# The opening of two expert layers moved into the cross attention ahead of them, whose token loop is written out

**Profiler page.** How to read it: one execution, slowest core, us unless ns; L and a number is a source line. 1 busy time by engine, 2 the same in 40 slices (tenths; PEclk the granted TensorE clock), 3 DMA queues, 4 the chain that set the end, 5 groups by cost and what they waited for, 6 DMA issues and landing times. The chain is left out here.

```text
span 2017.4 us, 29913 instructions
## 1 busy us (share of the span) xinstructions
PE 1724.1 (85%) x9382; PEld 1320.1 (65%) x9382; DVE 1312.9 (65%) x3587; ACT 840.9 (42%) x2024; POOL 316.3 (16%) x324
## 2 busy tenths in 40 slices
PE   5278883479859999889994999998999999959998
PEld 2166662358636665688883666665799999946664
DVE  6968723578755563457775666765688888855553
ACT  3755643232234453455554333322433333335543
POOL 4766641100010000024443000000000000020000
PEclk9588896689979999899996999999999999979999
DMA  3000000000159977100006565461000000031111
GB/s 103 1 12 1 1 1 2 13 0 0 44 131 153 160 151 131 39 1 0 0 0 186 114 149 97 95 147 61 1 1 0 0 0 0 0 116 39 41 41 38
DMA packets 58243, 104.29 MB, mean 52 GB/s; under 512 B 9247, under 2 KB 13447, under 8 KB 58152
## 3 DMA queue, kind: packets, MB, share of 16 engines
q1 hardware_dynamic: 56872, 101.61, 22.7%
q10 hardware_dynamic: 1280, 1.59, 0.3%
HBM read 100.75 MB, written 2.42 MB: 51 GB/s over the span
## 5 line engine op out<-in xcount | busy, mean ns | idle before, releaser
L487 PE MATMUL L_ffn_ps_acc<-L_ffn_hidden,L_ffn_down 128*128 128x512 f32 x792 | 408.2, 599 | 16.3 <-ACT L_ffn_hidden L545 7.7
L261 PE MATMUL L_ffn_ps_h<-L_ffn_x_high,L_ffn_up_high 128*128 128x512 f32 x528 | 366.2, 694 | 0.0
L1149 ACT ACTIVATE L_xattn_prob<-L_xattn_ps_s,L_xattn_less 128x154 f32<-128x154 f32 (+1 forms) x394 | 199.6, 515 | 296.8 <-DVE L_xattn_share L1191 212.0
L1115 PE MATMUL L_xattn_ps_o<-L_xattn_values,L_xattn_probT 128*128 128x128 f32 (+3 forms) x1920 | 245.8, 275 | 0.0
L1115 PEld LDWEIGHTS L_xattn_ps_o<-L_xattn_values,L_xattn_probT 128*128 128x128 f32 (+1 forms) x1920 | 229.5, 192 | 0.0
L1179 DVE TENSOR_REDUCE L_xattn_less<-L_xattn_ps_s 128x1 f32<-128x616 f32 (+1 forms) x198 | 158.0, 798 | 94.8 <-PE L_xattn_ps_s L263 94.8
L262 PE MATMUL L_ffn_ps_h<-L_ffn_x_low,L_ffn_up_high 128*128 128x512 f32 x528 | 212.1, 402 | 0.0
L263 PE MATMUL L_ffn_ps_h<-L_ffn_x_high,L_ffn_up_low 128*128 128x512 f32 x528 | 211.3, 400 | 0.0
L487 PEld LDWEIGHTS L_ffn_ps_acc<-L_ffn_hidden,L_ffn_down 128*128 128x128 f32 x792 | 147.7, 191 | 55.3 <-issue 24.4
L261 PEld LDWEIGHTS L_ffn_ps_h<-L_ffn_x_high,L_ffn_up_high 128*128 128x128 f32 x528 | 102.5, 194 | 101.6 <-issue 83.2
L262 PEld LDWEIGHTS L_ffn_ps_h<-L_ffn_x_low,L_ffn_up_high 128*128 128x128 f32 x528 | 102.3, 194 | 98.4 <-issue 91.6
(11 more groups left out here) (445 smaller groups left out, 3247.9 us busy)
## 6 DMA issues: line engine op xcount, KB each, us to landing
L_ffn_share<-L_ffn_shares SPq DMA_DIRECT2D x128, 512.0 KB, 14.1
L_ffn_up<-L_ffn_ups SPq DMA_DIRECT2D x16, 512.0 KB, 6.2
L_ffn_share<-L_ffn_shares SPq DMA_DIRECT2D x32, 256.0 KB, 3.7
L_ffn_down<-L_ffn_downs SPq DMA_DIRECT2D x8, 512.0 KB, 7.9
L_ffn_down<-L_ffn_downs SPq DMA_DIRECT2D x8, 256.0 KB, 5.9
l_cos<-dft_cos SPq DMA_DIRECT2D x1, 1024.0 KB, 6.5
l_sin<-dft_sin SPq DMA_DIRECT2D x1, 1024.0 KB, 8.4
L_ffn_shares<-L_ffn_share_T ACTq DMA_DIRECT2D x8, 128.0 KB, 2.3
```

The costliest lines, as they stand in the source:

```text
L261: pe.matmul(out, w_high, x_high, start=True, stop=False)
L487: pe.matmul(ps_acc[:], down[:, c, :], hidden[:, n % HIDDEN, :], start=(c == 0), stop=(c == N - 1 and kind != "gelu")).then_inc(hid_used, 1)
L1115: mm = pe.matmul(ps_o[:, 0:DIM], probT[0:rows, k % 2, c, :], v, start=(G == 1 or u == 0) and c == 0, stop=(G == 1 or u == U - 1) and c == ...
L1149: ins = nc.scalar.activation(out, scores, ACT.Exp, bias=less[:, k % 2, g:g + 1], accum_out=total[:, k % 2, g:g + 1])
```

**Starting point.**

| | before |
|---|---|
| median of 3 runs, us | 2011.47 |
| profiled execution's own time, us | 2019.13 |
| its span in the trace, us | 2017.4 |
| mean granted TensorE clock | 0.926 |
| busy: PE, DVE, ACT, POOL | 85%, 65%, 42%, 16% |
| 885 to 1050 (loop of layer 2): PE, DVE busy of each 15 us | 13.1 to 14.0, 11.0 to 12.1 |
| 1065 to 1080 and 1080 to 1095: PE busy of 15 us, granted clock | 8.06, 0.62 and 6.43, 0.58 |
| 1500 to 1600 (loop of layer 3): PE, DVE busy of 100 us | 100.00, 81.15 |
| 1775 to 1790: PE busy of 15 us, granted clock | 3.09, 0.51 |

**Task.**

```python
x = x + tanh(g_xattn[2]) * L2_xattn(layernorm(x), ctx_768, ...)   # 16 heads of 64
x = x + tanh(g_ffn[2])   * L2_ffn(layernorm(x), ...)
x = x + tanh(g_xattn[3]) * L3_xattn(layernorm(x), ctx_768, ...)   # 8 heads of 128, keys of all 4 batches
x = x + tanh(g_ffn[3])   * L3_ffn(layernorm(x), ...)

def L2_ffn(h):                        # 64 experts of 64, 8 picked, one shared expert
    affinity = sigmoid(h @ router_w)
    top_scores, top_idx = top_k(affinity, 8)
    top_w = top_scores / (sum(top_scores) + 1e-9)
    routed = sum_e  (silu(h @ gate[e]) * (h @ up[e]) * top_w[e]) @ down[e]
    return routed + (silu(h @ shared_gate) * (h @ shared_up)) @ shared_down

def L3_ffn(h):                        # 8 experts of 512, 2 picked
    probs = softmax(h @ Wg + bg); topk_probs = top_k(probs, 2) / sum
    return sum_e weight[e] * (gelu(h @ W1[e] + b1[e]) @ W2[e] + b2[e])
```

**Change tried.** Layers 2 and 3 get an object Opening that owns the buffers and semaphores of the expert layer's first block. It is made ahead of the attention. In the attention's token loop, after the first 16 units in layer 2 and the first 32 in layer 3 (the first block's four tiles), it does the norm, the turn, the logits, the routing and the shares of that block, a part in each unit. Early in the same loop its first group of weights (in layer 2 the shared expert, in layer 3 eight units) is loaded, cast and split. The sigmoid is an exponential, an addition and a reciprocal in that place. The token loop is written out, with constant addresses and counts, and the copy of a tile ahead of its cast is left out. In the expert layer the first block then starts with its products; later groups of weights are cast between the units, each some units ahead of its use. The shares of the first block are read back during the loop, two of four ring slots in layer 2 and all four in layer 3. Layer 1 keeps the old expert layer as moe1.

```diff
+class Opening:
+    def fetch(self, sp, a):
+        sp.dma_start(self.router[:], ...).then_inc(self.router_in, 16)
...
+        sp.dma_start(self.up[:], a[p + "_ups"][:, 0:self.up.shape[1]]).then_inc(self.up_in, 16)
+        sp.dma_start(self.down[:]..., a[p + "_downs"][:, 0:self.count * DIM]).then_inc(self.down_in, 16)
+    def spread_shares(self, sp):
+        sp.wait_ge(self.share_kept, 1)
+        sp.dma_start(self.share_dram[:, 0:BLOCK], self.shareT[:, 0, :]).then_inc(self.share_out[0], 16)
+        sp.wait_ge(self.share_out[0], 16)
+        for q in range(self.slots):
+            self.load_share(sp, 0, q)
+    def split_weights(self, pool):
+        pool.wait_ge(self.up_cast, 1)
+        pool.tensor_tensor(self.up_low[:], self.up[:], self.up_high[:], ALU.subtract).then_inc(self.up_split, 1)
+    def cast_weights(self, act):
+        act.wait_ge(self.up_in, 16)
+        self.nc.scalar.activation(self.up_high[:], self.up[:], ACT.Copy).then_inc(self.up_cast, 1)
+    def turn_tile(self, pe, j, bank):
+        pe.wait_ge(self.normed, j + 1)
+        mm = pe.transpose(bank[:, PART:2 * PART], self.m.xn[:, j, :], self.m.ident[:])
+    def keep_tile(self, dve, j, bank):
+        self.made.did(dve.tensor_copy(self.m.xt[:, j * PART:(j + 1) * PART], bank[:, PART:2 * PART]))
+    def turn_logits(self, pe, bank):
+        for j in range(PER_BLOCK):
+            mm = pe.matmul(self.logits_in(bank)[:, j, :], self.m.xt[:, j * PART:(j + 1) * PART], self.router[:], start=True, stop=True)
+    def sigmoid(self, dve):
+        if self.kind != "gelu":
+            dve.wait_ge(self.exp_done, 1)
+            self.step(dve.tensor_scalar(self.score[:], self.score[:], 1.0, None, ALU.add))
+            dve.reciprocal(self.score[:], self.score[:]).then_inc(self.score_ready, 1)
...  (norm_stats, norm_apply, split_x, rank_pairs, best_eight, over_total, route: as in moe before)

 def attention_tokens(...)
+            @block.sync
+            def _(sp):
+                o.fetch(sp, a)
+                o.spread_shares(sp)
...  PE, ahead of the transposes of unit n
+                    late = n - 1 - FREE
+                    if 4 <= late <= 7:
+                        o.turn_tile(pe, late - 4, ps_b)
+                    if late == 9:
+                        o.turn_logits(pe, ps_b)
+                    if COLUMNS <= late <= COLUMNS + 1:
+                        o.turn_columns(pe, late - COLUMNS, ps_b)
...
-                with pe.Fori(0, TURNS) as it:
-                    for k in range(UNITS):
-                        pe.wait_ge(prob_ready, it * UNITS + k + 2)
-                        scores(it, k + 3)
-                        turned(it, k + 1)
-                        weighted(it, k)
+                for n in range(TOTAL):
+                    if n + 3 < TOTAL:
+                        pe.wait_ge(prob_ready, n + 2)
+                    scores(n + 3)
+                    turned(n + 1)
+                    weighted(n)
...  ScalarE
+                for n in range(TOTAL):
+                    exponentials(n + 2)
+                    late = n - FREE
+                    if n == 4:
+                        o.cast_weights(act)
+                    if late == 1:
+                        o.root(act)
+                    if late == 10:
+                        o.exponential(act)
...  VectorE
-                def fetch(tile, half):
-                    dve.tensor_scalar(tile_x[:, half, :], m.xt[:, bass.ds(tile * PART, PART)], 1.0, None, ALU.mult).then_inc(fetched, 1)
-                    dve.wait_ge(fetched, tile + 1)
-                    dve.tensor_copy(x_high[:, half, :], tile_x[:, half, :]).then_inc(high_ready, 1)
+                def fetch(tile):
+                    rows = m.xt[:, tile * PART:(tile + 1) * PART]
+                    dve.tensor_copy(x_high[:, tile % 2, :], rows).then_inc(high_ready, 1)
...
+                    late = n - FREE
+                    if late == 0:
+                        dve.wait_ge(x_added, FREE if G == 1 else PER_BLOCK)
+                        o.norm_stats(dve, 0)
+                    if late == 2:
+                        o.norm_apply(dve, 0)
+                    if late == 10:
+                        o.split_x(dve, 0)
+                    if late == 12:
+                        o.sigmoid(dve)
+                    if 13 <= late < 13 + o.parts and (o.kind != "gelu" or late > 13):
+                        o.route(dve, 0, late - 13, None)
...  GpSimd
+                if G > 1:
+                    scale(0)
+                    for n in range(TOTAL):
+                        scale(n + 1)
+                        if n == 6:
+                            o.split_weights(pool)
+                else:
+                    o.split_weights(pool)

 def moe(nc, m, a, mix, o):
...  SyncE: groups of weights from 1 on; shares of block 0 only from slot o.slots on
+                    if g == 0:
+                        continue
...
+                        if t == 0 and q < o.slots:
+                            continue
...  PE
-                turn_norm(0)
-                turn_logits(0)
-                for n in range(AHEAD if S else 0):
-                    hidden_products(n)
-                turn_shares(0)
-                for n in range(0 if S else AHEAD):
+                for n in range(AHEAD):
                     hidden_products(n)
...  ScalarE
-                cast_weights(0)
-                root(0)
-                keep_norm(0)
-                for g in range(1, len(GROUPS) // 2):
-                    cast_weights(g)
-                scores(0)
                 for n in range(S):
                     unit(n)
-                for g in range(max(len(GROUPS) // 2, 1), len(GROUPS)):
-                    cast_weights(g)
-                keep_shares(0)
+                cast_weights(1)
                 for n in range(S, UNITS):
                     t, c = divmod(n, N)
+                    for g in range(2, len(GROUPS)):
+                        if t == 0 and c == max(GROUPS[g - 1][0] - 4, S):
+                            cast_weights(g)
...  VectorE
-                norm_stats(0)
-                norm_apply(0)
-                split_x(0)
-                for part in range(12):
-                    route(0, part)
```

More of the change, by code:

```diff
@@ L298, in moe, with weight, down @@
         sem = lambda n: m.semaphore(nc, f"{p}_{n}")
[L299 to L314, removed]
+        FIRST = GROUPS[0][1]
+        rest_high, rest_low = sb("up_high", [DIM, (N - FIRST) * UPS * PART], FP32R), sb("up_low", [DIM, (N - FIRST) * UPS * PART], FP32R)
+        up = sb("up", [DIM, 4 * 1024])
+        rest_down = sb("down", [PART, N - FIRST, DIM])
+        def weight(c, u):
+            n = (c if c < FIRST else c - FIRST) * UPS + u
+            return tuple(v[:, n * PART:(n + 1) * PART] for v in ((o.up_high, o.up_low) if c < FIRST else (rest_high, rest_low)))
+        def down(c):
+            return o.down[:, c, :] if c < FIRST else rest_down[:, c - FIRST, :]
+        in_group = lambda v, g: v[:, (GROUPS[g][0] - FIRST) * UPS * PART:(GROUPS[g][0] - FIRST + GROUPS[g][1]) * UPS * PART]
+        raw_group = lambda g: up[:, (g - 1) % 4 * 1024:(g - 1) % 4 * 1024 + 1024]
+        if o.slots < SHARE_RING:
+            o.more_shares = sb("share_rest", [PART, SHARE_RING - o.slots, 1 if kind == "gelu" else 4, BLOCK])
+        o.x_high.append(sb("x_high_odd", [DIM, BLOCK], FP32R))
+        o.x_low.append(sb("x_low_odd", [DIM, BLOCK], FP32R))
+        share_dram, shareT, x_high, x_low = o.share_dram, o.shareT, o.x_high, o.x_low
         middle = sb("middle", [PART, MIDDLE, BLOCK])
@@ L365, in wait_shares @@
                 eng.wait_ge(share_in[ring], (16 if kind == "gelu" else 32) * (turn + 1))
-            return share[:, ring, 0 if kind == "gelu" else j % 4, :]
+            return o.slot(ring)[:, 0 if kind == "gelu" else j % 4, :]
         with nc.Block() as block:
@@ L370, in _ @@
             def _(sp):
[L371 to L375, removed]
+                if kind == "gelu":
                     sp.dma_start(bias_up[:], a[p + "_b1"]).then_inc(bias_in, 16)
@@ L392, in _ @@
                                        before * (32 if kind == "relu2" else N) + (0 if kind == "relu2" else S) + 4 * place + 4)
[L393 to L399, removed]
+                        o.load_share(sp, t, q)
             @block.gpsimd
             def _(pool):
[L403 to L408, removed]
+                for g in range(1, len(GROUPS)):
                     pool.wait_ge(up_cast, g + 1)
-                    pool.tensor_tensor(in_group(up_low, g), raw_group(g), in_group(up_high, g), ALU.subtract).then_inc(up_split, 1)
+                    pool.tensor_tensor(in_group(rest_low, g), raw_group(g), in_group(rest_high, g), ALU.subtract).then_inc(up_split, 1)
             @block.tensor
@@ L481, in _ @@
                         turn_shares(t + 1)
-                    if t == 0 and c == GROUPS[mix.group_of(c)][0]:
+                    if t == 0 and c == 0:
+                        pe.wait_ge(o.down_in, 16)
```

(121 more changed lines are left out.)

1033 lines of the change are left out of this document (768 added, 265 removed).

**Outcome.** The kernel now needs 2.8% less time.

The changed kernel takes 1955.63 us, the median of four runs (1954.04 to 1956.82). The kernel before took 2012.53 us beside it (four runs, 2010.36 to 2013.83). The ratio is 0.9718, with an interval of 0.9701 to 0.9735: 56.9 us gained, where 23 were forecast.

A forecast was written before the change was run, and what follows sets the result against it. Token loops were taken as bound by TensorE, the expert layers' openings by a serial chain. 25 + 21 + 5 - 13 - 6 - 9 = 23 us gained, 2011.5 - 23 = 1988 us, range 1970 to 2006.

The forecast's parts named there:

- The opening: Starts of expert layers 2 and 3: serial chain leaves the path, first products come sooner, 25 and 21 us gained.
- The loop's form: Token loops of layers 2 and 3: leaving out the tile copy gives some 5 us.
- The work laced into the loops: Token loops: routing little hidden, table switches and new TensorE work cost 13 us in layer 2, 6 in layer 3.
- Later weights split beside the running products: Both expert layers: casting and splitting later weights overlaps running products, multiplies lengthened beside GpSimd, 9 us lost.
- The rival: Written-out loops: instruction fetching holds TensorE 0.4 us in each of 192 units, 77 us, about 2065; slower given 0.09.

**Why the forecast had the direction right and the size wrong.**

**The measured outcome has two causes of nearly the same size.** The kernel gained 56.9 us (ratio 0.9718). With only the written-out loops, and the opening left in the expert layer, it took 1991.31 us, 0.9870 of the kernel before: 26 us. The rest, 0.9718 over 0.9870, is 0.985 or 31 us, and is the opening moved into the loop, with the later weights cast between the units.

**The opening, forecast 25 + 21 us of shortened chain: right.** The product that TensorE reached 41.3 us after layer 2's attention is reached after 16.1 us, 25.2 less. In layer 3 it is 9.3 instead of 31.5 us, 22.2 less. The chain of norm, routing and shares that held TensorE there is gone from the path; what is left in layer 2 is a wait of 5.53 us for the second group of weights, as the forecast had it. The granted clock gained as well. Behind layer 2's attention, with TensorE busy 8.06, 6.43 and 8.31 of 15 us, it was 0.62, 0.58 and 0.77 in three stretches before (1065 to 1110), means of its levels 1.00 and 0.50; after, it is 0.77 in one (1050 to 1065) and then 1.00.

**The loop's form, forecast "some 5 us" for the copy left out and nothing for the writing out: this is the step that failed.** It measured 26 us (23 to 29). The forecast took both loops for bound by TensorE, with units 2.51 us apart. In layer 2 that held for three units of four (2.51 to 2.56); the fourth, with a fetch, took 3.70 us, and TensorE was busy for only 13.1 to 14.0 of 15 us. The forecast saw that a fetch held TensorE 0.96 us, with a cast of 1.23 us "lengthened by GpSimd", but priced the missing copy as a bit of work saved. It didn't ask what the order of starts would be afterwards. In layer 2's loop each reciprocal on VectorE releases a scaling of 1.21 us on GpSimd, and VectorE's fetch of a later tile (copy, cast, subtraction) stands right behind the reciprocal. A cast or subtraction that starts while the scaling runs, 0.06 us or more behind its start, lasts until 0.09 to 0.15 us after the scaling's end. Started sooner, it takes 0.2 or 0.3 us, and the scaling pays at most 0.16 us. Starts after the reciprocal, in us (negative: before it), in brackets how long the operation took; one fetch of each run:

| | copy | cast | subtraction | GpSimd | unit with a fetch |
|---|---|---|---|---|---|
| before | 0.09 (0.20) | 0.32 (1.23) | 1.58 (0.29) | 0.25 (1.21) | 3.70 |
| before, copy left out | none | 0.09 (0.20) | 0.32 (1.29) | 0.25 (1.21) | 3.43 |
| loops written out, no copy | none | 0.09 (0.20) | 0.32 (0.29) | 0.31 (1.37) | 2.71 |
| the whole change | none | 0.09 (0.20) | 0.32 (0.29) | 0.31 (1.37) | 2.70 |
| the change, copy put back | 0.09 (0.20) | 0.32 (0.23) | 0.58 (1.18) | 0.32 (1.30) | 3.65 |
| the change, copy put back ahead of the reciprocal | -0.13 (0.22) | 0.12 (0.23) | 0.38 (1.30) | 0.32 (1.21) | 3.70 |
| before, whole fetch ahead of the reciprocal | -0.72 (0.22) | -0.47 (0.23) | -0.21 (0.29) | 0.25 (1.21) | 3.28 |

Leaving out the copy alone took the kernel from 2016.17 to 2006.49 us (0.9948), and only passed the collision on from the cast to the subtraction. Putting the copy back into the changed kernel gave 1972.64 us (0.9778), a loss of 12 us, and putting it one instruction earlier, ahead of the reciprocal, didn't help (0.9792): the subtraction was then 0.06 us late. Writing out and leaving out the copy were both needed: the first let GpSimd start 0.06 us later, the second let the subtraction come 0.26 us sooner, and together the subtraction was no longer late. Fourteen fetches at 3.70 less 2.71 us are 13.9 us of the 18.5 that layer 2's loop gained in the traces (188.05 to 169.59). The order as such was shown with one swap of two calls in the kernel before, the whole fetch ahead of the reciprocal: cast and subtraction took 0.23 and 0.29 us with the copy still there, and the kernel gained 8 us (0.9962). It gained no more because the scaling then started late and held TensorE 0.56 us.

The rest in layer 2 is the written-out loop's lack of work past the end. The hardware loop fetched two tiles more than there are, 18 instead of 16, and each of these collided too: two units at 3.70 instead of 2.52 us are 2.4 us. It also ran the scores of three more units than there are, 67 instead of 64 in layer 2 and 131 instead of 128 in layer 3; that leaves 2.2 us of the 18.5. Layer 3, in whose loop GpSimd scales nothing, gained 5 us from the new form (330.63 to 325.57): 3 when the copy alone was left out (327.57; its units with a fetch fell from 2.69 to 2.51 us, the length of the others), and 2 with the tail.

The Trainium skill, page "SBUF — State Buffer", section "Who interferes with whom", says that VectorE and GpSimd share a pair of ports held as an exclusive lock for a whole instruction, that casts and operations with two inputs in SBUF can need it, and that whoever issues first gets it. The traces agree where the starts lie apart: 1.23 and 1.29 us for a cast and a subtraction that started 0.07 us behind the scaling, 0.20 for a cast that started ahead of it. Where the subtraction and the scaling start within 0.01 us of each other, the trace can't tell who issued first; there the scaling was the one to pay, 1.37 instead of 1.21 us, which is less than the whole 0.29 us of the subtraction.

**The work laced into the loops, forecast 13 + 6 us lost: twice what it cost.** The loops with that work take 174.84 and 330.00 us, without it 169.59 and 325.57: 9.7 us. The forecast carried over the price of the drawn-out fetch (0.96 us of TensorE's time for a cast of 1.23) and took little of the routing to be hidden. VectorE got 13.7 us of new work in layer 2's loop and 9.8 in layer 3's, and the loops grew by 5.3 and 4.4 us, so more than half fell into time that VectorE had free. Not all did: in 15 us with the routing laced in VectorE was busy 14.05 and TensorE 13.73, ahead of it 11.27 and 15.00. And 1.7 of layer 3's 4.4 us are a single cast that met GpSimd's split of the first weights.

**Later weights split beside the running products, forecast 9 us lost: some 2 by difference.** The forecast rested on a multiply that took 2.46 us beside GpSimd's splitting. The chains of 25.2 and 22.2 us reached the expert layers' whole times as 26.2 and 18.9; no run takes the splitting apart from the rest. Single multiplies there were still long, one 2.60 us in layer 2 and one 2.86 in layer 3, but VectorE had the slack: in the 15 us around the first it was busy 10.99, and TensorE 15.00.

**The rival, a stall for fetching the written-out instructions (2065 us): it did not occur.** With only the loops written out, units without a fetch take 2.51 to 2.56 us in layer 2 and 2.51 to 2.53 in layer 3, as they did in the hardware loop, and in the changed kernel TensorE is busy 100.00 of 100 us in layer 3's loop. Instruction packets read rose from 42 to 70 on one queue and from 49 to 65 on another.

The forecast fell 34 us short: 21 are the loop's form, and the two costs put too high by 9 and 7 us make up the rest and a little more. By the stages of the traces the gain is 25.2 + 22.2 - 9.7 - 2.3 + 23.5 (both loops: 188.05 less 169.59 and 330.63 less 325.57) or 59 us, where 2.3 is itself a difference of these stages; 4.6 us more lie outside them, 3.0 of these ahead of layer 2. The traces differ by 63.6 us; 56.9 were timed.

Left open: why GpSimd starts its scaling 0.31 us after the reciprocal in the written-out program and 0.25 in the hardware loop. In the hardware loop's programs it is 0.24 to 0.26 for all 65 scalings. In the written-out ones it is 0.24 to 0.26 for the first two, which wait for the reciprocal alone, and 0.30 to 0.32 (once 0.60) for those after them, which first wait for TensorE's transposes. So the delay doesn't come with every instruction of a written-out program, but no run takes the waits apart.

**What to carry to other kernels.**

Where VectorE and GpSimd both work from SBUF, read the start times of the two and not the durations alone: an operation that is long because it started 0.07 us too late isn't cured by shortening it, but by what starts first. When an operation is removed, write down which operation stands in its place when the other engine starts, and price that one. In a loop written out by hand, count also the work past the end that the hardware loop did.

**What the runs showed of the hardware.**

The margin of such a meeting of VectorE and GpSimd is small. A subtraction that started 0.06 or 0.07 us after GpSimd's scaling took 1.30 and 1.29 us; one that started 0.01 us after it by the trace took 0.29, and the scaling 1.37. With the copy put back into the changed kernel, a cast recorded as starting together with the scaling took 0.23, and the scaling 1.30. What lies between 0.01 and 0.06 us no run shows.

In each kernel that had an operation of layer 2's fetch drawn out it was one operation, the first to start behind GpSimd: 1.23 us as a cast, 1.18 to 1.30 as a subtraction. In the changed kernel's loop of layer 3 a weight group's split on GpSimd does the same once: the cast that started inside it took 1.89 us, and that unit 4.18 instead of 2.52. Timeline of the kernel after, VectorE and GpSimd:

```profile
1413.21 2.37 POOL L384 TENSOR_TENSOR L_ffn_first_up_low<-L_ffn_first_up,L_ffn_first_up_high 128x1024 fp32r<-128x1024 f32 x1 [17.17 <-ACT L_ffn_first_up_high L388]
...
1413.77 1.89 DVE L1317 CAST L_xattn_x_high<-x_norm_T 128x128 fp32r<-128x128 f32 x1
```

The cast ends at 1415.66, 0.08 us after the split's end at 1415.58.

Writing out 192 units cost nothing that these traces show in the units without a fetch. The changed kernel executed 28382 instructions, the looped one 29913.
